# Sixteen images of layer 0 inside attention in place of 24, with GpSimd's order and the pair loads changed

### Which function is being tuned?

```python
# layer 0
p2 = x[:, :, _I2] * x[:, :, _J2]
y2 = einsum('bgihw,goi->bgohw', p2, W2) + b2
p3 = x[:, :, _I3] * x[:, :, _J3] * x[:, :, _K3]
y3 = einsum('bgihw,goi->bgohw', p3, W3) + b3
l = inp + y2 * beta2 + y3 * beta3 * 0.1
# layer 1
g = clip(_bn(conv1x1(l, w_inside)), 0.0, 6.0)
theta = l[:, :32]
f = einsum('niab,nicd->nabcd', theta, theta)
f = softmax(f.reshape(n, h * w, h, w), axis=1)
f = softmax(f.reshape(n, h * w, h * w), axis=2)
out = einsum('nabcd,nicd->niab', f, g) / h * w
out = _bn(depthwise3x3(out, w_dw)) + l
```

### What does the change do?

`MOVED` is the number of images whose layer 0 is computed inside attention; the opening stage takes the others. `CONV_LAT`, `PAIR_LAT` and `PROD_LAT` are delays that the planner assumes: from an image's last sum to the first step of its convolution (20000 ns before), from the loads' issue to the pair product (14000 before), and from the end of the pair product to the matmuls that read it (`LAT`, 60, before). The loads of the partners into XJ get a function and a semaphore of their own; they wait for the previous pair product, where before they waited with XI for the previous step's matmuls.

```diff
-MOVED = 24
+MOVED = 16
-PAIR_LAT = 14000
+PAIR_LAT = 8000
+CONV_LAT = 40000
+PROD_LAT = 3000

     def pair_ready(k):
-        return pair_issue(k) + PAIR_LAT
+        return max(pair_issue(k), partner_issue(k)) + PAIR_LAT
+
+    def partner_issue(k):
+        return end_p.get(k - 1, inf) if k else 0.0
...
-                v = max(tp, free, free_slot(q - 2), end_p.get(n_t, inf) + LAT, factor_ready(n_t) + LAT,
+                v = max(tp, free, free_slot(q - 2), end_p.get(n_t, inf) + PROD_LAT, factor_ready(n_t) + LAT,
                         tile_at.get(pace[n_t], inf) if pace[n_t] > 0 else 0.0)
...
-            cg.append((max(tg, image_end.get(conv[0][0], inf) + 20000), 1, "conv"))
+            cg.append((max(tg, image_end.get(conv[0][0], inf) + CONV_LAT), 1, "conv"))
...
+        at["partner", k] = partner_issue(k)
...
             def pair_in(k):
                 n, w = of_step(k)
                 if k:
                     e.wait_ge(pe_f, fill_of("t", k - 1) + 1)
+                for t in range(2):
+                    e.dma_start(XI[:, t, :], x[n, 32 * t:32 * t + 32, w].unsqueeze(1).broadcast_to([32, 4, SC])).then_inc(s_pair, 16)
+
+            def partner_in(k):
+                n, w = of_step(k)
+                if k:
+                    e.wait_ge(g_p2, k)
                 else:
                     e.wait_ge(g_one, 1)
-                for t in range(2):
-                    e.dma_start(XI[:, t, :], x[n, 32 * t:32 * t + 32, w].unsqueeze(1).broadcast_to([32, 4, SC])).then_inc(s_pair, 16)
                 for d, src in ((1, x), (2, xs[2]), (3, xs[3])):
-                    e.dma_start(XJ[d:128:4, :, :], src[n, :, w].rearrange("(t c) w -> c t w", t=2)).then_inc(s_pair, 16)
+                    e.dma_start(XJ[d:128:4, :, :], src[n, :, w].rearrange("(t c) w -> c t w", t=2)).then_inc(s_part, 16)
...
+                        todo.append((at["partner", k], partner_in, (k,)))
                         todo.append((at["pair", k], pair_in, (k,)))
...
             def product(k):
-                e.wait_ge(s_pair, 80 * (k + 1))
+                e.wait_ge(s_pair, 32 * (k + 1))
+                e.wait_ge(s_part, 48 * (k + 1))
                 e.tensor_tensor(XI[:, :, :], XI[:, :, :], XJ[:, :, :], ALU.mult).then_inc(g_p2, 1)
```

More of the change, by code:

```diff
@@ L957, in build @@
         s_pair = sem("pair")
+        s_part = sem("part")
         s_fac = sem("fac")
```

### Where does the old version spend its time?

How to read it: one execution, slowest core, us unless ns; L and a number is a source line. 1 busy time by engine, 2 the same in 40 slices (tenths; PEclk the granted TensorE clock), 3 DMA queues, 4 the chain that set the end, 5 groups by cost and what they waited for, 6 DMA issues and landing times.

```text
span 5254.2 us, 91825 instructions
## 1 busy us (share of the span) xinstructions
PE 5045.8 (96%) x32492; PEld 2352.9 (45%) x32492; DVE 4445.8 (85%) x8615; ACT 4672.5 (89%) x2508; POOL 4566.2 (87%) x1654
## 2 busy tenths in 40 slices
PE   9899999999999999999999999999999999999999
PEld 3444444444444444444444444444444444444444
DVE  8788888888888888888888888888888888888887
ACT  8688989988998898899899998898988898898998
POOL 6459898988898899889989888899898989878997
PEclk9899999999999999999999999999999999999999
DMA  8544555444555454555454455444555454454211
GB/s 167 128 111 102 143 139 135 122 121 123 129 140 132 111 123 111 140 127 143 119 125 124 122 134 135 119 124 112 134 128 140 116 131 116 122 132 94 62 30 41
DMA packets 419511, 631.28 MB, mean 120 GB/s; under 512 B 183350, under 2 KB 371823, under 8 KB 413552
## 3 DMA queue, kind: packets, MB, share of 16 engines
q1 hardware_dynamic: 417952, 624.53, 48.4%
q10 hardware_dynamic: 1104, 0.89, 0.1%
HBM read 519.21 MB, written 102.74 MB: 118 GB/s over the span
## 4 chain that ended last, share of the span: by engine, by line
PE 48%; POOL 18%; issue 15%; ACT 8%; DVE 4%; SPq 4%; DMA 3%; DVEq 0%; POOLq 0%
PE at_AV L1669 21%; PE at_S L1602 13%; POOL at_ZP L1287 7%; PE at_AV L1675 7%; POOL at_OUTB L1317 5%; ACT at_ring L1352 5%; ACT at_ring L1358 4%; POOL at_ZB L1308 2%; DVE at_ring L1442 2%; PE at_S L1626 2%; PE l_TY L824 2%; POOL at_XI L1291 2%; DMA at_ZB<-rzd 2%; PE at_AV L1633 2%; PE at_AV L1665 1%
## 5 line engine op out<-in xcount | busy, mean ns | idle before, releaser
L1442 DVE TENSOR_SCALAR_CACHE_REDUCE at_ring<-at_S 128x1344 f32<-128x1344 f32 (+2 forms) x2352 | 2893.0, 1241 | 263.7 <-PE at_S L1602 240.0
L1352 ACT ACTIVATE at_ring<-at_ring,at_NM 128x3136 f32<-128x3136 f32 x784 | 2278.6, 2906 | 526.1 <-DVE at_NM L1454 522.6
L1669 PE MATMUL at_AV<-at_ring,at_GT 128*64 128x392 f32 x12800 | 2352.4, 504 | 22.5 <-DVE at_ACC L1550 4.9
L1287 POOL TENSOR_TENSOR at_ZP<-at_ZP,at_ring 128x1568 f32<-128x1568 f32 x640 | 2264.0, 3570 | 51.8 <-ACT at_ring L1358 43.5
L1358 ACT ACTIVATE at_ring<-at_ring,at_RZ 128x3136 f32<-128x3136 f32 x784 | 2273.0, 2899 | 0.7 <-DVE at_RZ L1462 0.7
L1602 PE MATMUL at_S<-at_THM,at_THS 128*128 128x448 f32 x5376 | 1434.1, 392 | 48.7 <-DVE at_ring L1442 24.1
L1669 PEld LDWEIGHTS at_AV<-at_ring,at_GT 128*64 128x64 f32 x12800 | 834.5, 137 | 1252.7 <-issue 1054.3
L1602 PEld LDWEIGHTS at_S<-at_THM,at_THS 128*128 128x128 f32 x5376 | 920.7, 189 | 765.9 <-DVE at_ring L1442 339.1
L1317 POOL TENSOR_TENSOR at_OUTB<-at_OUTB,at_ZB 128x1568 f32<-128x1568 f32 x246 | 879.9, 3577 | 16.8
L1675 PE MATMUL at_AV<-at_ring,at_ones 128*32 128x392 f32 x6656 | 645.0, 501 | 12.1 <-DVE at_ACC L1550 4.5
L1552 DVE TENSOR_TENSOR at_ACC<-at_AV,at_ACC 128x392 f32<-128x392 f32 x772 | 432.6, 561 | 115.3 <-PE at_AV L1669 108.2
(11 more groups left out here) (106 smaller groups left out, 2599.9 us busy)
## 6 DMA issues: line engine op xcount, KB each, us to landing
at_XB<-in_x SPq DMA_DIRECT2D x672, 224.0 KB, 3.7
at_XI<-in_x SPq DMA_DIRECT2D x336, 224.0 KB, 2.9
at_XJ<-in_x SPq DMA_DIRECT2D x504, 112.0 KB, 2.8
at_THM<-hld SPq DMA_DIRECT2D x128, 392.0 KB, 7.3
at_THS<-hld SPq DMA_DIRECT2D x256, 192.0 KB, 3.8
at_CIN<-att SPq DMA_DIRECT2D x62, 406.0 KB, 7.0
at_ZB<-rzd SPq DMA_DIRECT2D x62, 406.0 KB, 7.9
att<-at_ACC SPq DMA_DIRECT2D x248, 98.0 KB
```

The lines of the kernel that those rows point to most:

```text
L1287: e.tensor_tensor(z, z, v, ALU.add).then_inc(g_add, 1)
L1352: e.activation(v, v, ACT.Exp, bias=NM[:, i:i + 1], accum_out=ZS[:, i:i + 1]).then_inc(a_p1, 1)
L1442: e.tensor_scalar(ring[:, s % RING, SC * a_:SC * b].rearrange("p (b w) -> p b w", w=SC), PS[:, p.run_slot[k] % 2, bank:bank + b - a_, 0:SC ...
L1669: ins = e.matmul(dst[64 * j:64 * j + 64, 0:QC], GT[fl.n % 2][:, keys_of(fl.n, t), :], ring[:, slot, q:q + QC], start=(i == 0), stop=(i == ...
```

### What were the times without the change?

| | before |
|---|---|
| median of 3 runs | 5255.1 us |
| profiled execution, own time | 5256.16 us |
| its span | 5254.2 us |
| mean granted TensorE clock | 0.987 of full speed |
| PE (TensorE) busy | 5045.8 us, 96% |
| ACT (ScalarE) busy | 4672.5 us, 89% |
| POOL (GpSimd) busy | 4566.2 us, 87% |
| DVE (VectorE) busy | 4445.8 us, 85% |

### Faster or slower?

New time over old: 0.9965, so close to no change.

The changed kernel takes 5241.6 us (median of 7 runs, 5239.1 to 5248.1) against 5260.2 us (7 runs) for the kernel before: ratio 0.9965, 95% interval 0.9954 to 0.9976, so 18.6 us or 0.35% faster.

What follows compares the result with a forecast made beforehand. TensorE was taken to set the time between the opening stage and the end, busy 96% of the span. The terms summed as 5255 + 175 - 150 - 35 - 10 = 5235 us, range 5190 to 5285.

Steps and rivals of the forecast that it cites:

- The opening stage: Serial stage before attention: eight more images are 49 units at 3.57 us each, +175 us.
- The removed steps: Attention: 56 of 168 layer-0 steps go, taken at 2.7 us each, -150 us.
- The orders at the steps that stay: The 112 remaining steps: later convolution, earlier pair product and partners loaded ahead take most of 51 us of wait, -35 us.
- The clock: Granted clock, 0.987 in the mean, loses a little where TensorE stands; about -10 us.
- GpSimd's wait before the convolution: GpSimd stands 172.5 us before an image's first convolution step, for reciprocal sums; whatever is ordered behind it is late.
- The other side: Attention: a step is worth only 2.2 us (-123 us), GpSimd waits return renamed, 5297 us; chance of slower 0.22.

### Why was the prediction right in time and wrong in its parts?

**The cause.** Eight images went back into an opening stage, which grew by 177 us, and the attention that lost their 56 steps shrank by 187 us in the profiled executions (by 196 us with the medians' difference of 18.6 us). Of the 187.4 us, about 108 are the steps' own matmuls on TensorE, 27 are less time in the two largest groups of matmuls, the scores and the weighted sums, whose count didn't change, and 53 are less idle time of TensorE. Moving the images alone gave 5248.8 us, 14 of the 18.6 us, because TensorE lost 56 steps of work and, with it, two thirds of its waits for pair products that came late. The new delays and the semaphore added about 5 us to that (ratio 0.9974 to 0.9965, intervals that overlap). With 24 images kept inside, these same delays and the semaphore gave 5241.2 us, 22 us by themselves. So either half of the change gives most of what both give, and once the orders are new the move is worth nothing.

**The opening stage.** It was put at 49 units of 3.57 us, +175 us; it measured +177.1 us. Right.

**The removed steps.** They were put at 2.7 us each, -150 us. With the images moved alone the attention gave back 177 + 14 = 191 us, 3.4 us a step. The term was too small by 41 us. Part of that is the wait for the pair product: the forecast gave a third of its 76.7 us to the removed steps, and 51 us went with them. The price depends on the order it is taken from. Between 24 and 16 images it is (177 + 0)/56 = 3.2 us with the new orders as given, and (177 - 18)/56 = 2.8 us with the partners' loads issued together with XI's, near the 2.7 us that was forecast. VectorE's arithmetic is little of it: with its two products in a step cut from 2.29 to 0.69 us, by leaving 384 of 448 columns unmultiplied, the kernel took 5221.0 us, 19 to 21 us less over 112 steps.

**The orders at the steps that stay.** This is the step that failed: -35 us for a later convolution, an earlier product and partners loaded ahead. The wait was foreseen to vanish and did, 76.7 to 0 us, but 51 us of it went by the move alone, so only 25.8 us were left for the orders. Those brought about 5 us. It was luck that the total came right: the steps were forecast 41 us too small and the orders some 30 us too large, and with the 10 us of clock, which the 191 us already hold, the errors cancelled. The forecast attention total was -195 us, the measured one -187 to -196.

**The clock.** It was put at -10 us and tied to the vanished wait. In the profiled executions the mean rose from 0.987 to 0.990, but it was 0.991 with the images moved alone and still 0.987 with the new orders alone. The scores and the weighted sums, with their unchanged count, follow it: 27.1 us less in the changed kernel, 29.7 with the images moved alone, 7.2 with the orders alone. As an estimate, a mean clock higher by 0.003 over 5245 us is worth about 16 us. So this term was not too large, but it belonged to the move. No run changed the clock alone.

**GpSimd's wait before the convolution.** The forecast read 172.5 us of GpSimd's idle time as a cause of late products. In the kernel before it was one: in 25 of the 27 cases in which TensorE waited for a pair product, 71.0 of the 76.7 us, GpSimd had worked without a pause of 0.3 us since it stood before a convolution's first step, 5 to 110 us earlier. The Trainium skill's page "PSUM — Partial Sum Buffer", section "Engine vs sequencer instructions", says that GpSimd's queue is strictly first in, first out; the trace agrees, as the delay is handed on from item to item in the listed order: after the longest of these waits, 17.2 us, a product came late 70 us on. With 16 images, adding only the later convolution took TensorE's wait from 25.8 us to none (5239.1 us in place of 5248.8). But the later convolution wasn't needed: in the changed kernel with the convolution's delay put back, GpSimd stood 171.5 us again, TensorE waited once for a product, 1.5 us, and the time was 5243.5 us against 5241.6. What mattered is whether anything needed soon stands behind the wait.

**The other side.** The rival path to 5297 us needed a step at 2.2 us, TensorE's own work in it (the traces show 1.9 us of busy time), and waits that come back under other names. The second half did occur, with 24 images: the new orders took the product's wait from 76.7 to 3.0 us and gained 22 us in all, for TensorE then waited 42.9 us, from 9.4, behind evictions that wait for stores. Issuing the partners' loads in one function with XI's again, still with 24 images, took 5224.2 us, 17 us less in the medians and 12 in the ratios, whose intervals just overlap; so the separate semaphore, with its wait in the shared loads' queue, is most likely a loss there. At 16 images it is neutral (5241.6 us with, 5244.8 without).

**What stays open.** Why the new orders make the stores late even with joined loads (VectorE waits 81.3 us for them against 49.0 before), how much of the 27 us in the two unchanged groups is the clock, and what the shorter delay from loads to product (14000 to 8000 ns) does by itself, wasn't tried.

### What carries over to other kernels?

Two remedies for one wait don't add: before summing them, ask how much of the wait the first leaves for the second. The best mix measured here keeps 24 images, the new orders and the single function of loads (5224 us against 5242), so a change made of three parts should be timed by its parts. A load put early into an in-order queue with a wait of its own can delay the stores listed behind it; look at the queue's waits and at who waits for those stores. And before dividing a fall in busy time by what was removed, look at the groups whose count didn't change.

### What was unexpected on the hardware?

GpSimd's idle time hardly changed, 688 us before and 691 after, while its causes did: the 172.5 us before the convolution went, and the waits of the pooled sums grew from 270.6 to 348.3 us. Such a wait can cost something long after it ends, when the engine is so busy that it never catches up: a pair product came late up to 110 us behind it. And 178 us of VectorE's work, on an engine busy 85% of the span, was worth 19 to 21 us, about the 21.3 us that TensorE had waited for it directly.
